# An eight-core transformer block: the first residual added on VectorE, weight loads spread out, and a low part of w1 computed earlier

**Trace summary.** The page is one execution under the profiler, slowest core; times in us unless marked ns, Lnnn a source line. Parts: engine busy times, 40 slices in busy tenths (PEclk is TensorE's granted clock), DMA queues, the critical chain, the costliest instruction groups (busy, mean ns, idle before and its releaser), DMA issues.

```text
span 169.8 us, 3831 instructions; the slowest of 8 cores (167.3 to 169.8 us)
## 1 busy us (share of the span) xinstructions
PE 161.9 (95%) x1374; PEld 135.0 (80%) x1374; DVE 129.0 (76%) x255; ACT 123.4 (73%) x255; POOL 81.0 (48%) x158
## 2 busy tenths in 40 slices
PE   7999998999995999999999999999999999999993
PEld 5468776899984988988868778888888788888792
DVE  1489766599999998860416879987988889977483
ACT  3269796666578279794854949999999998776560
POOL 3028712001958053643407858886767820890430
PEclk9999999999998799999999999999999999999999
DMA  5899942995576101500064000000000000000003
GB/s 130 260 236 304 334 183 42 357 239 147 207 247 197 50 4 23 224 0 0 0 251 124 2 1 5 1 5 3 1 7 5 1 1 7 1 5 2 4 1 122
DMA packets 4210, 15.85 MB, mean 93 GB/s; under 512 B 480, under 2 KB 1248, under 8 KB 2784
## 3 DMA queue, kind: packets, MB, share of 16 engines
q1 hardware_dynamic: 4192, 15.62, 29.6%
HBM read 15.02 MB, written 0.52 MB: 92 GB/s over the span
## 4 chain that ended last, share of the span: by engine, by line
PE 71%; DVE 15%; ACT 5%; issue 4%; DMA 3%; SPq 0%; DVEq 0%; ACTq 0%
PE banks L394 27%; PE banks L644 10%; PE banks L667 10%; PE banks L678 9%; PE banks L475 3%; DMA ct<-in_ctx 3%; PE banks L533 3%; DVE qn L1092 2%; PE banks L449 2%; DVE nmax L1002 2%; DVE w1l L1045 1%; DVE w2l L1049 1%; PE banks L636 1%; PE banks L620 1%; DVE stats L976 1%
## 5 line engine op out<-in xcount | busy, mean ns | idle before, releaser
L1147 DVE TENSOR_REDUCE nmx<-banks 128x1 f32<-128x512 f32 x64 | 41.2, 684 | 6.4 <-PE banks L644 6.2
L893 ACT ACTIVATE wt<-banks 128x512 f32<-128x512 f32 x64 | 34.8, 596 | 4.8 <-PE banks L667 4.0
L644 PE MATMUL banks<-kst,qst 128*128 128x512 f32 x64 | 28.0, 442 | 0.0
L667 PE MATMUL banks<-qst,kst 128*128 128x256 f32 x128 | 25.9, 291 | 0.1
L667 PEld LDWEIGHTS banks<-qst,kst 128*128 128x128 f32 x128 | 21.0, 188 | 4.1 <-ACT wt L893 1.7
L678 PE MATMUL banks<-wt,va 128*17 128x128 f32 x512 | 17.1, 274 | 0.1
L394 PE MATMUL banks<-x2h,w1h 128*128 128x256 f32 x48 | 14.4, 300 | 2.0 <-ACT w1h L764 2.0
L1249 POOL TENSOR_TENSOR kr<-kr,rbuf 128x512 f32<-128x512 f32 x4 | 8.0, 2016 | 14.2 <-DVE kr L1067 14.2
L806 ACT ACTIVATE gh<-banks,small_sb 128x256 fp32r<-128x256 f32 x16 | 6.7, 475 | 11.0 <-PE banks L394 8.3
L678 PEld LDWEIGHTS banks<-wt,va 128*17 128x17 f32 x512 | 12.6, 97 | 2.5 <-issue 0.5
L644 PEld LDWEIGHTS banks<-kst,qst 128*128 128x128 f32 x64 | 12.0, 189 | 3.0 <-issue 2.7
(11 more groups left out here) (220 smaller groups left out, 424.1 us busy)
## 6 DMA issues: line engine op xcount, KB each, us to landing
w1r<-in_w SPq DMA_DIRECT2D x4, 1024.0 KB, 14.0
w2r<-in_w SPq DMA_DIRECT2D x4, 1024.0 KB, 7.7
wkv<-in_wkv SPq DMA_DIRECT2D x2, 512.0 KB, 8.6
w1r<-in_l_wq SPq DMA_DIRECT2D x1, 1024.0 KB, 5.1
w2r<-in_l_wout SPq DMA_DIRECT2D x1, 1024.0 KB, 5.0
w2r<-in_l_wt SPq DMA_DIRECT2D x1, 1024.0 KB, 5.1
ct<-in_ctx SPq DMA_DIRECT2D x2, 256.0 KB, 5.1
x<-in_x SPq DMA_DIRECT2D x1, 512.0 KB, 7.9
```

The source lines that it names most:

```text
L644: pe.matmul(wait_bank(pe, "M", (u, n)), qst[:, u % RING, n // 2, n % 2, :], kst[:, 2 * q + n // 2, :], start=True, stop=True).then_inc(fil ...
L667: mm = pe.matmul(bank[number % SCORE_BANKS][:, pr * 2 * P:(pr + 1) * 2 * P], kst[:, 2 * q + pr, cols(n)], qst[:, u % RING, pr].rearrange(" ...
L893: act.activation(wt[:, number % WT_RING, :], bank[number % SCORE_BANKS], ACT.Exp, scale=float(HD) ** -0.5).then_inc(exp_done, 1)
L1147: dve.tensor_reduce(nmx[:, u, n:n + 1], group(dve, "M", (u, n)), AX.X, ALU.max, negate=True).then_inc(emptied("M", (u, n)), 1)
```

**Old kernel.**

| what | value |
|---|---|
| time, median of 2 runs | 172.23 us (172.16 to 172.3) |
| profiled execution: its own time, and span of its slowest core | 171.53 us, 169.8 us |
| busy share of the span: TensorE, VectorE, ScalarE, GpSimd | 95%, 76%, 73%, 48% |
| `hidden` matmuls of 256 columns at 45.53, 45.65, 45.77 us | one each 0.12 us |
| `second` matmuls of 512 columns at 48.63, 48.85, 49.08 us | one each 0.23 us |
| VectorE busy from 35 to 60 us, by stretches of 5 us | 5.00 of 5.00 in each |
| granted TensorE clock, 45 to 50, 50 to 55, 55 to 60, 60 to 65 us | 1.00, 0.89, 0.77, 1.00 |
| idle of VectorE before the two statistics reads of `XM`, at 25.93 and 27.74 us | 2.08, 0.71 us |
| issue to landing of a w1 chunk of 1024 KB, median | 14.0 us |
| first use of w1 on ScalarE | 22.42 us |

**Reference program.**

```python
# x (4, 512, 512), ctx (4, 512, 256), pos (4, 512, 2)
q = ctx @ Wq0.T + bq;  k = ctx @ Wk0.T + bk                  # 128 wide
x = x + layernorm(x) @ softmax(q @ k.T)                      # first residual
h = layernorm(x)                                             # every token is selected
w = sigmoid(h @ router_weight + router_bias)
x = x + h + w * (gelu(h @ w1 + b1) @ w2 + b2)                # 512 -> 2048 -> 512
q = rope(layernorm(x) @ Wq);  k, v = split(ctx @ Wkv);  k = rope(k)   # 32 heads of 16
x = x + (softmax(q @ k.T / 4) @ v) @ Wout + bout
w_t = clip(round(weight / mean(abs(weight))), -1, 1) * mean(abs(weight))
x = x + layernorm(x) @ w_t.T + bias
```

**Change tried.** Four things change. (1) The identity matmuls and ScalarE's copies of `XM` go; VectorE adds the bank to `x` in SBUF, and takes statistics and normalisation from SBUF, one token tile after the other. The mixing matmuls are reordered (k outside, tile inside), and part of the third key product stands ahead of the second transpose. (2) On VectorE the low part of chunk 2 of w1 stands ahead of the rotations of key tiles 2 and 3 and of the two dot products with the router weight; the dot products, and the tanh on ScalarE that reads them, stand later. The first quarter of w1's first low part stands ahead of the residual. (3) The loads of the key weights, w1 and w2 wait for named PSUM groups instead of being issued at once. (4) On GpSimd the four key additions stand ahead of the additions of `xn`.

```diff
--- before.py
+++ after.py
@@ -347,25 +347,37 @@
             sp.dma_start(small[:], t["small"]).then_inc(ld["small"], 16)
             sp.dma_start(wkv[:, 1], t["wkv"][:, :, D:2 * D]).then_inc(ld["wv"], 16)
             sp.dma_start(x[:], t["x"]).then_inc(ld["x"], 16)
+
+            def load_w1(c):
+                sp.dma_start(w1r[c % SLOTS][:], t["w1"][c] if c < CHUNKS else t["l1_wq"]).then_inc(ld_w1[c], 16)
+
+            def load_w2(c):
+                src = t["w2"][c] if c < CHUNKS else t["l1_wout"] if c == CHUNK_OUT else t["l1_wt"]
+                sp.dma_start(w2r[c % SLOTS][:], src).then_inc(ld_w2[c], 16)
+
+            group(sp, "QKP", 0)
             sp.dma_start(wkv[:, 0], t["wkv"][:, :, 0:D]).then_inc(ld["wk"], 16)
-            sp.dma_start(w1r[0][:], t["w1"][0]).then_inc(ld_w1[0], 16)
+            group(sp, "E", 0)
+            load_w1(0)
+            group(sp, "E", CT - 1)
+            load_w1(1)
+            group(sp, "XT", 0)
+            load_w1(2)
+            group(sp, "XM", T - 1)
+            load_w2(0)
             sp.dma_start(rw[:], t["rw"]).then_inc(ld["rw"], 16)
             sp.dma_start(b2[:], t["b2"]).then_inc(ld["b2"], 16)
-            for c in range(1, SLOTS):
-                sp.dma_start(w1r[c][:], t["w1"][c]).then_inc(ld_w1[c], 16)
-
-            sp.wait_ge(filled("XM", T - 1), PLAN["XM", T - 1][1] + 1)
-            for c in range(SLOTS):
-                sp.dma_start(w2r[c][:], t["w2"][c]).then_inc(ld_w2[c], 16)
-
-            for c in range(SLOTS, CHUNKS + 1):
-                last = 2 * (c - SLOTS) + 1
-                sp.wait_ge(filled("F1", last), PLAN["F1", last][1] + 1)
-                sp.dma_start(w1r[c % SLOTS][:], t["w1"][c] if c < CHUNKS else t["l1_wq"]).then_inc(ld_w1[c], 16)
+            group(sp, "X2T", T - 1)
+            load_w2(1)
+            group(sp, "F1", 1)
+            load_w1(3)
+            group(sp, "F1", 2)
+            load_w2(2)
+            group(sp, "F1", 3)
+            load_w1(CHUNK_Q)
             for c in range(SLOTS, CHUNKS + 2):
                 sp.wait_ge(f2_chunk, c - SLOTS + 1)
-                src = t["w2"][c] if c < CHUNKS else t["l1_wout"] if c == CHUNK_OUT else t["l1_wt"]
-                sp.dma_start(w2r[c % SLOTS][:], src).then_inc(ld_w2[c], 16)
+                load_w2(c)
 
             sp.wait_ge(filled("F2", 1), PLAN["F2", 1][1] + 1)
             sp.dma_start(boutb[:], t["bout"]).then_inc(ld["bout"], 16)
@@ -417,11 +429,11 @@
                 for _ in range(count):
                     pe.matmul(wait_bank(pe, kind, n), cth[:, 0, 0:P], cth[:, 0, :], start=True, stop=True)
 
-            def keys_values(kind, half, i, parts=(0, 1)):
-
-                dst = wait_bank(pe, kind, i) if parts[0] == 0 else bank[PLAN[kind, i][0]]
+            def keys_values(kind, half, i, parts=(0, 1), blocks=range(KC)):
+
+                dst = wait_bank(pe, kind, i) if parts[0] == 0 and blocks[0] == 0 else bank[PLAN[kind, i][0]]
                 if 0 in parts:
-                    product(dst, [(a_[:, k, cols(i)], wkvh[half][:, k, :]) for k in range(KC) for a_ in (cth, ctl)], True, False)
+                    product(dst, [(a_[:, k, cols(i)], wkvh[half][:, k, :]) for k in blocks for a_ in (cth, ctl)], blocks[0] == 0, False)
                 if 1 in parts:
                     product(dst, [(cth[:, k, cols(i)], wkvl[half][:, k, :]) for k in range(KC)], False, True).then_inc(filled(kind, i), 1)
 
@@ -457,11 +469,6 @@
                     if i == CT - 1:
                         tr.then_inc(filled("AT", k), 1)
 
-            def residual(i, first):
-                pe.wait_ge(ld["x"], 16)
-                dst = wait_bank(pe, "XM", i) if first else bank[PLAN["XM", i][0]]
-                pe.matmul(dst, ident, x[:, i, :], start=first, stop=False)
-
             for i in range(CT - 1):
                 transpose_rows(i)
             transpose_tokens("XT", 0, 0)
@@ -472,32 +479,33 @@
 
                 for k in range(k0, k1):
                     done(k)
-                    mm = pe.matmul(bank[PLAN["XM", i][0]], x_[:, k, cols(i)], att_[:, k, :], start=(i == 0 and x_ is xth and att_ is atth and k == 0),
-                                   stop=(att_ is attl and k == CT - 1))
+                    mm = pe.matmul(bank[PLAN["XM", i][0]], x_[:, k, cols(i)], att_[:, k, :], start=(x_ is xth and att_ is atth and k == 0),
+                                   stop=(i == 0 and att_ is attl or i == 1 and x_ is xtl) and k == CT - 1)
                 return mm
 
-            residual(1, True)
-            wait_bank(pe, "XM", 0)
-            pe.wait_ge(xt_hi, 1)
-            mix(0, xth, atth, lambda k: pe.wait_ge(at_hi, k + 1), 0, 2)
-            residual(0, False)
-            mix(0, xth, atth, lambda k: pe.wait_ge(at_hi, k + 1), 2, CT)
+            for k in range(CT):
+                for i in range(T):
+                    if k == 0:
+                        wait_bank(pe, "XM", i)
+                        pe.wait_ge(xt_hi, i + 1)
+                    mix(i, xth, atth, lambda k: pe.wait_ge(at_hi, k + 1), k, k + 1)
             wait_read(pe, "XT", 0)
             mix(0, xtl, atth, lambda k: None)
-            pe.wait_ge(xt_hi, 2)
-            mix(1, xth, atth, lambda k: None)
             mix(0, xth, attl, lambda k: wait_read(pe, "AT", k)).then_inc(filled("XM", 0), 1)
+            mix(1, xth, attl, lambda k: None)
             wait_read(pe, "XT", 1)
-            mix(1, xtl, atth, lambda k: None)
-            mix(1, xth, attl, lambda k: None).then_inc(filled("XM", 1), 1)
+            mix(1, xtl, atth, lambda k: None).then_inc(filled("XM", 1), 1)
+
 
             pe.wait_ge(wkv_hi, 2)
             pe.wait_ge(wkv_lo, 2)
             keys_values("KP", 0, 0)
             transpose_tokens("X2T", 1, 0)
             keys_values("KP", 0, 1)
+            keys_values("KP", 0, 2, (0,), (0,))
             transpose_tokens("X2T", 1, 1)
-            keys_values("KP", 0, 2)
+            keys_values("KP", 0, 2, (0,), (1,))
+            keys_values("KP", 0, 2, (1,))
 
             def hidden(p):
 
@@ -780,21 +788,15 @@
             round_tokens("XT", 0, xth, xt_hi)
             for k in range(CT):
                 act.activation(atth[:, k, :], group(act, "AT", k), ACT.Copy).then_inc(at_hi, 1)
-                if k == 1:
+                if k == 0:
                     round_tokens("XT", 1, xth, xt_hi)
             act.wait_ge(ld_w1[0], 16)
             for k in range(KF):
                 act.activation(w1h[0][:, k], w1r[0][:, k], ACT.Copy).then_inc(w1_first_hi, 1)
             w1_round(1)
             act.activation(warm[:, 2:3], minus_half, ACT.Gelu_apprx_tanh)
-            def read_back(i):
-                act.wait_ge(ln_xn, T + i + 1)
-                act.activation(x[:, i, :], bank[PLAN["XM", i][0]], ACT.Copy).then_inc(emptied("XM", i), 1)
-
-            read_back(0)
             round_tokens("X2T", 0, x2h, x2_hi)
             round_tokens("X2T", 1, x2h, x2_hi)
-            read_back(1)
 
             def gelu_pair(p):
                 c = p // 2
@@ -831,14 +833,14 @@
             gelu_pair(0)
             gelu_pair(1)
             gelu(1)
-            act.wait_ge(z_done, T)
-            act.activation(tz[:], zr[:], ACT.Tanh, scale=0.5, bias=half_rb[:, 0:1]).then_inc(z_tanh, 1)
             w2_round(1)
             w1_round(3)
             act.wait_ge(const_set, 1)
             w2_round(2)
             gelu_pair(4)
             gelu_pair(5)
+            act.wait_ge(z_done, T)
+            act.activation(tz[:], zr[:], ACT.Tanh, scale=0.5, bias=half_rb[:, 0:1]).then_inc(z_tanh, 1)
             key_round(0)
             key_round(1)
             w2_round(3)
@@ -1030,11 +1032,9 @@
             for i in range(T):
                 ln_apply(0, i)
             rest_tokens("XT", 0, xtl, xth, xt_hi)
-            for k in range(2):
+            for k in range(CT):
                 att_rest(k)
             rest_tokens("XT", 1, xtl, xth, xt_hi)
-            for k in range(2, CT):
-                att_rest(k)
 
             def w1_rest(c):
                 dve.wait_ge(w1_his, c)
@@ -1048,11 +1048,18 @@
                 dve.wait_ge(w2_his, c + 1)
                 dve.tensor_tensor(w2l[c % SLOTS][:], w2r[c % SLOTS][:], f32(w2h[c % SLOTS][:]), ALU.subtract).then_inc(w2_los, 1)
 
-            for i in range(T):
-                ln_stats_of(1, i, group(dve, "XM", i))
-                ln_variance(1, i)
-            for i in range(T):
-                ln_apply(1, i, bank[PLAN["XM", i][0]])
+            def residual(i):
+                dve.tensor_tensor(x[:, i, :], group(dve, "XM", i), x[:, i, :], ALU.add).then_inc(emptied("XM", i), 1)
+
+            w1_first_rest(0)
+            residual(0)
+            wait_read(dve, "XM", 0)
+            ln_moments(1, 0)
+            residual(1)
+            ln_apply(1, 0)
+            wait_read(dve, "XM", 1)
+            ln_moments(1, 1)
+            ln_apply(1, 1)
             for i in range(T):
                 rest_tokens("X2T", i, x2l, x2h, x2_hi)
```

(19 more changed lines are left out.)

**Forecast.** The prediction took TensorE to bound the kernel almost throughout, waiting on VectorE where the change acts. Stall with clock 3.6 plus first residual 1.6 gave 5.2 us: 172.2 - 5.2 = 167.0 us, range 165.6 to 169.3.

**Outcome.** Run time went down by 2.6%.

The kernel takes 167.49 us (median of 11 runs, 166.34 to 169.6) against 171.93 us before (median of 10 runs). The ratio is 0.974, 95% interval 0.9695 to 0.9785: faster by 2.6%, or 4.4 us. The profiled execution took 166.52 us; its slowest core has a span of 164.7 us, 5.1 us less than before, and a granted clock of 1.000, where six of the eight cores of before had 0.989 or 0.990. In some executions, of the kernel before too, two or more cores show a clock of 0.82 to 0.87 throughout and take 10 us or more longer: the medians count such executions, the ratios and their intervals do not.

A forecast was written before the change was run, and what follows sets the result against it.

The forecast's parts named there:

- The main cause: Before hidden(4): TensorE's 2.04 us wait for chunk 2 of w1 goes, with its clock cost; gain 2.0 + 1.6 = 3.6 us.
- The clock as a term of its own: After that wait, the 48 matmuls of hidden(4) and hidden(5) take 7.3 us instead of 5.7, so 1.6 more are lost.
- The first residual: Ahead of the second layer norm: identity matmuls leave the chain, about 1 us; first transposes and hidden product 1.6 us earlier.
- The slack it claimed: On VectorE, low part ends near 45, TensorE asks near 50 us; later low parts end before readers; loads land before use.
- The way to slower: Later w1 loads take 14.0 us, ScalarE rounds from 27, stall stays, colder clock: 175.7 us; slower by over 2%, 0.03.

**Why the prediction was right.**

- **The main cause** is that the low part of chunk 2 of w1 no longer ends after TensorE asks for it. TensorE had stood idle 2.04 us before the fifth pair of hidden blocks, and then ran part of it at a granted clock of 0.89 and 0.77 by stretch. With only that reordering of VectorE's queue, and the tanh on ScalarE and the additions on GpSimd moved to match, the kernel took 167.85 us, ratio 0.9763 (0.9615 to 0.9912), its trace has no such wait, and by the point nearly all of the full change's 0.974 is there. That the wait is for VectorE is shown by 0.6 us of VectorE work alone, put back ahead of that low part in a kernel with a shorter gap: the gap grew from 1.73 to 2.33 us. The prediction put 2.0 us on the wait and 1.6 us on the clock, 3.6 in all; the traces of before and after give 2.2 and 1.5, 3.7 in all. Its 1.6 came from 7.3 us for 48 matmuls, counted to the end of the last one; from start to start they took 7.14 us (53.55 to 60.69), which gives 1.4 us over 48 x 0.12.
- **The clock as a term of its own** was right. With 18 useless matmuls in the place of the idle time, the fifth pair started no earlier, but the clock stayed full from 50 to 60 us on all eight cores, and the kernel took 170.2 us, ratio 0.9888 (0.9759 to 1.0017). Over its four executions 1 of 32 cores had a mean clock of 0.990 or lower, against 19 of 32 in the kernel before on the same chip. The Trainium skill, page "TensorE: Matmul & The Clock Gate", section "What's actually happening", gives the clock two levels, 1.2 and 2.4 GHz. This trace agrees: matmuls of 256 columns start 0.21 us apart behind the gap and 0.12 elsewhere.
- **The first residual** was over-sized. The prediction let the second layer norm's first transposes and the first hidden product start 1.6 us earlier; they start 1.3 and 1.2 us earlier (29.62 to 28.34, 40.23 to 39.06 us). Two sizes in it were off. The identity matmuls gave about 0.7 us, not 1, since TensorE then waits 0.39 us for ScalarE's rounded attention before its first mixing matmul and spreads the first eight over 2.44 us, where 8 x 0.23 = 1.8 would do: the mixing ends at 26.82 instead of 27.54 us. And the second residual add, 0.69 us, stands between the first tile's statistics and its normalisation at 27.70 us.
- **The two parts are worth less together than apart.** With the residual moved and VectorE's order as before, the gap went from 2.04 to between 1.70 and 1.85 us. Behind it the clock stayed at 1.00 on all cores in the profiled execution, but over seven executions 13 of 56 cores (eight for each execution) had a mean clock of 0.990 or lower, against 95 of 160 before; the ratio was 0.9855 (0.9802 to 0.9907), 2.5 us. The reordering without the residual gave 4.1 us. Their sum, 6.6 us, is more than the measured 4.4. The intervals are wide, but the traces name up to 1.8 us that both parts win and that can be won only once: the clock's 1.5 and 0.3 of the gap. The prediction counted the clock once, with the wait, which is right for the two together; it says nothing of what either part is worth by itself.
- **The slack it claimed** was there. VectorE ends the third low part at 44.87 us (forecast near 45) and TensorE asks at 50.17 (near 50). No low part behind it is waited for, and with the loads alone spread out the ratio was 0.9966 (0.9904 to 1.0028).
- **The way to slower** did not come about. Chunks of w1 that are issued later land in 6.9 us (median) instead of 14.0, and ScalarE first rounds w1 at 22.38 instead of 22.42 us. After the context at the start, ScalarE waits once for a load on that core, 0.32 us for w2 at 33.99 us, off the chain.
- **167.0 forecast, 167.49 measured.** The sum was 5.2 us; the spans of the slowest cores differ by 5.1, and the timed medians by 4.4. The 0.7 us between these were not traced. One source is seen in the timed runs: the time is that of the slowest core, and in 5 of 12 executions of the kernel after, one or two cores have a clock of 0.987 to 0.990 and take some 1.5 to 3 us more than the rest (in one of them core 7 took 167.8 us, the others 163.8 to 165.0).

What the residual adds once the order is in place is not resolved by the time, since 0.974 and 0.9763 lie within each other's intervals. The span of the median core resolves it: 163.9 to 164.9 us in the twelve executions of the kernel after, 165.2 to 165.4 us in the four with the order alone, so about 0.7 us (the loads differ between the two as well, and the executions were not taken side by side).

**What to carry to other kernels.**

When TensorE waits for a conversion that another engine does in program order, look at what that queue runs ahead of it and let whatever has slack go behind; here two dot products and two rotations cost 3.7 us of TensorE by standing ahead of the subtraction that TensorE waited for. Look also at why that queue is late: part of its delay was GpSimd's work beside it. Price an idle gap of TensorE with the clock rows behind it, and count that price once when several changes shorten the same gap: one that shortened it from 2.0 to 1.8 us won the clock back on many cores, and 0.6 us of work on another engine lost it again. Count over many executions how many cores lose the clock; one trace can show all of them or none.

**What the runs showed of the hardware that was not expected.**

**The same gap lowers the clock on one core and not on another.** Gaps before the fifth pair of hidden blocks and the granted clock behind them, in the profiled executions: before the change 2.01 to 2.04 us lowered it on six cores, while core 5 kept 1.00 behind 2.03 us; with the loads alone spread out 2.00 to 2.03 us lowered it on five of eight; with the residual alone moved 1.70 to 1.85 us lowered it on none of eight, and 2.30 to 2.44 us, with the 0.6 us put back, on four of seven. All timed executions in which every core has a mean clock of at least 0.98 say how often: 0.990 or lower on 95 of 160 cores before, 30 of 64 with the loads spread out, 13 of 56 with the gap at 1.7 to 1.85 us, 55 of 96 with the 0.6 us put back, and 8 of 160 where there is no gap (the reordering alone, the useless matmuls, the full change); each execution counts with its eight cores. Since the time is that of the slowest core, one such core in eight is enough.

**A like loss occurs at the start.** In the profiled execution of the kernel with the reordering alone, the context lands late on core 1: ScalarE rounds its first half at 7.06 us, against 5.34 us on the slowest core of the kernel after. Core 1's TensorE timeline and a stretch of it:

```profile
1.04 5.13 PE L400 MATMUL banks<-zeros 128*128 128x512 f32 x12 [1.04 <-DVE zeros L927]
7.83 0.47 PE L408 MATMUL banks<-cth,wqkh 128*128 128x512 f32 x1 [1.67 <-ACT cth L733]
...
9.91 0.63 PE L408 MATMUL banks<-cth,wqkh 128*128 128x512 f32 x1
10.33 0.63 PE L410 MATMUL banks<-cth,wqkl 128*128 128x512 f32 x1
```
```profile
10.00:15.00 5.00, 4.95 (x17) 3.44 (x16) 2.87 (x9) 3.02 (x7) 2.44 (x2) 0.76 0.99 251
```

The matmuls of 512 columns start 0.42 us apart instead of 0.23, and this core's span is 167.8 us where the other seven have 164.4 to 165.8. The gap ahead is only 1.67 us, so its length alone does not decide. This is a candidate for the slow cores of the timed runs above; no run isolated it.

**VectorE and GpSimd slow each other down, and that made part of the gap.** In the kernel after, the first dot product takes 1.78 us while GpSimd adds, and the second, the same instruction, 0.68 us with GpSimd idle (its additions end at 54.27 us):

```profile
49.22 5.05 POOL L1326 TENSOR_TENSOR x<-x,xn 128x512 f32<-128x512 f32 x2
```

Before, these two additions stood earlier, and beside them the low part of the second pair of gelu blocks took 1.77 us instead of 0.68, as the first dot product took 1.78:

```profile
43.38 3.00 POOL L1318 TENSOR_TENSOR x<-x,xn 128x512 f32<-128x512 f32 x2
43.45 1.77 DVE L1079 TENSOR_TENSOR gl<-g,gh 128x512 fp32r<-128x512 f32 x1
```

On core 2 of the same execution both took 0.68 us and GpSimd's additions 4.21 us. There the low part of chunk 2 of w1 ended at 52.55 us, the gap was 1.14 us (the profile names no releaser for it), and the clock stayed at 1.00:

```profile
44.06 0.68 DVE L1092 CUSTOM_DVE_ANT_0 qn<-xn,rw_sb 128x512 f32<-128x512 f32 x1
52.66 0.35 PE L394 MATMUL banks<-x2h,w1h 128*128 128x256 f32 x1 [1.14 <-issue]
```

So GpSimd's additions of `xn`, which the change moves behind the key additions, bear on the gap too. By an estimate from these rows (1.77 or 1.78 against 0.68 us each), this low part and the two dot products, all three beside GpSimd on the slowest core, would be 3 x 1.1 = 3.3 us shorter without GpSimd beside them, which is more than the gap of 2.04 us. So either order, VectorE's or GpSimd's, may close it. Only the two together were run.

After the change the additions take 5.05 us instead of 3.00, and the low part of w2 beside them 3.38 us instead of 2.29. The collision has moved off the chain and not gone. The Trainium skill, page "SBUF — State Buffer", section "SBUF: two separate sides", has the two engines share one pair of ports under an exclusive lock; that agrees with these durations, though no run here tells a lock from a shared rate.
